# Linear attention: the first tile's keys and values prepared in two PSUM banks in turn, and the first scores ahead of the second tile's projections

### What is the reference?

```
def step(carry, inp):                      # chunk after chunk, causal
    s_kv, s_k = carry
    qc, kc, vc = inp
    kv_c = jnp.einsum('bhcd,bhce->bhcde', kc, vc)
    kv_scan = jnp.cumsum(kv_c, axis=2)
    out = jnp.einsum('bhcd,bhde->bhce', qc, s_kv) + jnp.einsum('bhcd,bhcde->bhce', qc, kv_scan)
    norm = jnp.sum(qc * s_k[:, :, None, :], axis=-1, keepdims=True) + jnp.sum(qc * jnp.cumsum(kc, axis=2), axis=-1, keepdims=True)
    out = out / jnp.maximum(norm, EPS)
...
glob = chunked_causal_linear_attention(q, k, v, chunk=chunk_size)
for lvl in range(num_levels):              # 4 levels, blocks of 2, 4, 8, 16 tokens
    block = 2 ** (lvl + 1)
    k_lvl = causal_block_mean(k, block) @ haar_Wk[lvl].T
    v_lvl = causal_block_mean(v, block) @ haar_Wv[lvl].T
    glob = glob + scale_w[lvl] * chunked_causal_linear_attention(q, k_lvl, v_lvl, chunk=chunk_size)
```

### Which lines change?

For tile 0 the seven steps write two banks in turn, the even ones bank 6, the odd ones bank 7; all other tiles use bank 7 as before. Bank 6 is free there, since the local attention's output in it has been read and the first scores come later. With two banks a step waits for the copy of the step two before it, and for what it reads. Step 6 waits for the copies of the values from step 4, since these too must have left bank 6. And `scores(0, 0)`, which stood behind the three projections of tile 1, stands ahead of them.

```diff
+        KEYBANK = (6, 7)
+
         def prep_pe(e, j, i):
-            bank = PS[:, 7, :]
+            bank = PS[:, KEYBANK[j > 0 or i % 2], :]
             h = htile(j)
             if j == 0 and i == 0:
                 e.wait_ge(b_w5, 2)
-            if i == 0 and j > 0:
+            if j == 0:
+                if i in (2, 3, 4):
+                    e.wait_ge(d_kvw, i - 1)
+                elif i >= 5:
+                    e.wait_ge(d_e, i - 4)
+                if i == 6:
+                    e.wait_ge(d_v9, 2)
+            elif i == 0:
                 e.wait_ge(d_v9, 4 * j)
             elif i in (1, 2, 3):
                 e.wait_ge(d_kvw, 3 * j + i)
             elif i in (4, 5, 6):
                 e.wait_ge(d_e, 3 * j + i - 3)
-            if i == 5:
+            if i == 5 and j > 0:
                 e.wait_ge(d_v9, 4 * j + 2)
...
         def prep_act(e, j):
...
-                bank = PS[:, 7, :]
+                bank = PS[:, KEYBANK[j > 0 or i % 2], :]
...
             e.wait_ge(d_v9, 4)
+            scores(0, 0)
             for i in range(3):
                 prep_pe(e, 1, i)
-            scores(0, 0)
```

### What did one profiled run look like?

One profiled execution on the slowest core, in us unless ns is written; L12 is line 12 of the kernel. 1 busy time (PEld: TensorE's weight loads), 2 busy tenths in 40 slices (PEclk: granted clock), 3 DMA queues, 4 the chain that ended last, 5 costly groups with the idle time before them and its releaser, 6 DMA issues.

```text
span 911.1 us, 24216 instructions
## 1 busy us (share of the span) xinstructions
PE 622.1 (68%) x10274; PEld 456.5 (50%) x10274; DVE 626.0 (69%) x1248; ACT 381.2 (42%) x905; POOL 313.2 (34%) x324
## 2 busy tenths in 40 slices
PE   3899999599999999999987889894200000000676
PEld 1588887366766777676766555474100000000665
DVE  6277875056766675676727553468999999998776
ACT  2566766333333343333223211236655454544134
POOL 6465655001001000100130001203588788787310
PEclk9999999789999999999998599997555555555587
DMA  5100000000000000000000022000000000000001
GB/s 190 21 7 13 14 15 13 2 2 3 4 14 3 3 14 3 3 3 3 4 3 1 1 51 44 1 1 2 0 0 0 0 0 1 0 0 0 2 1 47
DMA packets 8076, 11.14 MB, mean 12 GB/s; under 512 B 1296, under 2 KB 5648, under 8 KB 7840
## 3 DMA queue, kind: packets, MB, share of 16 engines
q1 hardware_dynamic: 7968, 9.60, 4.0%
HBM read 6.41 MB, written 1.08 MB: 8 GB/s over the span
## 4 chain that ended last, share of the span: by engine, by line
PE 55%; DVE 17%; issue 17%; POOL 6%; ACT 4%; DMA 1%; SPq 0%; POOLq 0%; DVEq 0%; ACTq 0%
PE PS L582 8%; PE PS L453 6%; PE PS L555 4%; PE PS L357 4%; PE PS L345 4%; PE PS L331 4%; PE PS L727 3%; PE PS L574 2%; PE PS L455 2%; PE PS L460 2%; POOL arena L1164 2%; PE PS L740 2%; PE PS L295 2%; PE PS L741 2%; DVE arena L633 1%
## 5 line engine op out<-in xcount | busy, mean ns | idle before, releaser
L644 DVE TENSOR_TENSOR arena<-PS,C 128x512 f32<-128x512 f32 x160 | 102.7, 684 | 95.3 <-PE PS L555 95.3
L944 PE MATMUL PS<-arena 64*64 64x8 f32 x112 | 8.4, 256 | 196.7 <-DVE arena L1329 192.7
L1061 ACT ACTIVATE arena<-arena 128x128 f32<-128x128 f32 x256 | 81.8, 390 | 94.7 <-DVE arena L1285 94.7
L944 PEld LDWEIGHTS PS<-arena 64*64 64x64 f32 x112 | 7.1, 213 | 199.4 <-DVE arena L1297 194.2
L697 POOL TENSOR_TENSOR arena<-arena 128x256 f32<-128x256 f32 x16 | 11.7, 731 | 273.8 <-DVE arena L664 273.8
L582 PEld LDWEIGHTS PS<-arena 128*64 128x64 f32 x2560 | 86.1, 137 | 32.2 <-issue 18.1
L582 PE MATMUL PS<-arena 128*64 128x18 f32 x2560 | 92.5, 211 | 0.0
L1147 POOL TENSOR_TENSOR arena<-arena 128x1024 f32<-128x1024 f32 x32 | 75.1, 2348 | 42.1 <-DVE arena L1285 42.1
L419 POOL TENSOR_TENSOR arena<-arena 128x512 f32<-128x512 f32 x64 | 66.5, 1039 | 53.1 <-DVE arena L402 50.5
L393 DVE TENSOR_TENSOR arena<-PS,C 128x512 f32<-128x512 f32 x64 | 43.8, 686 | 23.9 <-PE PS L331 23.9
L555 PE MATMUL PS<-arena 32*64 32x256 f32 x1280 | 55.7, 404 | 0.7 <-DVE arena L644 0.7
(11 more groups left out here) (254 smaller groups left out, 1505.2 us busy)
## 6 DMA issues: line engine op xcount, KB each, us to landing
W<-wpack SPq DMA_DIRECT2D x1, 2532.5 KB, 10.4
arena<-arena SPq DMA_DIRECT2D x128, 16.0 KB
arena<-carry_in SPq DMA_DIRECT2D x4, 512.0 KB, 7.9
X<-x SPq DMA_DIRECT2D x4, 256.0 KB, 3.8
out<-X SPq DMA_DIRECT2D x4, 256.0 KB, 2.3
C<-cpack SPq DMA_DIRECT2D x1, 529.0 KB, 5.7
wk<-wkT SPq DMA_DIRECT2D x1, 64.0 KB, 10.4
wv<-wvT SPq DMA_DIRECT2D x1, 64.0 KB, 10.6
```

The source lines that it names most:

```text
L644: e.tensor_tensor(AT[n % 4].rearrange("p (b h t) -> p b h t", b=2, h=4), PS[:, b0:b0 + 2, 0:256].rearrange("p b (h t) -> p b h t", h=4), t ...
L1061: e.activation(Ra[:, cols], Rs[(t - 1) % 4][:, cols], ACT.Copy, scale=alp[:, t, h:h + 1]).then_inc(l_Ra, 1)
```

### How fast was the old version?

| | us |
|---|---|
| median of three runs | 911.82 |
| lowest and highest of them | 909.96 and 911.89 |
| profiled execution | 912.98 |
| its span in the profile | 911.1 |

### What was expected?

PE bounds the loop; the start is bound by PE and ACT taking turns on one bank. Two banks 6.5 plus clock 1.7 gives 8.2 us off the 911.82 us median: 903.6 us, range 900.7 to 906.3.

### Did it help?

Faster: a run takes 0.83% less time than it did.

The changed kernel took 904.11 us (median of 11 runs), the kernel before 911.82 us. The ratio is 0.9917, with a 95% interval from 0.9898 to 0.9936: 0.8% faster. Measured again on another chip, beside some of the experiments, it had 904.88 us and 0.9914 (0.9883 to 0.9945). Three executions far longer than all others (1103.28 us of the kernel before, here; 1525.21 of banks only and 3109.95 of the kernel before, in the experiments) count in the medians alone, and without its one banks only has a median of 907.27 us instead of 907.76. The forecast was 903.6 us, between 900.7 and 906.3.

The account below looks back on a forecast made before the run.

Parts of the forecast that it names:

- The seven steps of tile 0: Start of the linear attention: two banks let steps overlap ACT's copies, last copy ends at 170.90 instead of 177.44, 6.54 us gained.
- the stated upper end of 6.8: Tile 0's steps: largest gain in us, if ACT's instructions overlap by 0.1 at each of three joints.
- 6.54 less 1.4: Tile 0's steps: of the 6.54 us gain, 1.4 is the lower clock under steps 5 and 6, the rest waits.
- A third bank: Tile 0's steps: would bring nearly nothing, since ACT is hardly idle from 163.10 on.
- The place of the scores: First scores ahead of tile 1's projections: worth nothing on the path, at a cost of 0 or 0.2 us.
- The clock: Tile 1's scores, projections and state: between 0 and 3.4 us gained if the clock falls less, middle 1.7 taken.
- the copy's 0.2: Tile 1's third projection: its copy, covered by the state alone, costs 0.2 us at the upper clock (0.50 against 0.69).
- The clock staying up for the whole stretch: Rival, start of the linear attention: clock never falls, 6.5 + 3.4 = 9.9 us gained, 901.9 us; chance 0.18.
- Banks in turn: Rival, tile 0: short idle times between alternating banks lower the clock already at 164, gain 3.8 us, 908.0 us; chance 0.06.
- The slower case: Rival: lower clock reaches into the loop; over its first 60 us, 16 us lost, 921 us; chance 0.02.
- In the sum nothing was to be lost behind the loop: After the loop: the kernel's end is tied to no absolute time, so nothing gives the gain back.

Follow-up runs that it names:

- banks only: The change without the moved scores: two banks for tile 0, first scores behind tile 1's projections as before; 907.76 us, again 905.54 us.
- clock held: Useless matmuls put in PE's idle times around tile 0 and tile 1's projections; kernel before 907.79 us, the change 901.67 us, two banks alone 905.39 us.
- scores only: The kernel before with one bank, only the first scores moved ahead of tile 1's projections; 912.49 us, ratio 0.9990.
- fillers: Useless matmuls added to the change, 14 ahead of the first scores, 5 and 3 between tile 1's projections; 901.67 us, again 901.89 us.
- the three kernels that fill the gap: The change with tile 1's projections ahead of the first scores: alone 898.41 us, with three banks 900.26, with useless matmuls ending the local attention 898.92.
- the gap filled: The change with tile 1's three projections moved ahead of the first scores, the first two writing banks 2 and 3; 898.41 us, ratio 0.9838.

### Why was the prediction right?

**The seven steps of tile 0.** Forecast 9.04 us from step 0 to the last copy (161.86 to 170.90), measured 8.72 in the change's profiles. The gain was 6.9 us with the clock's part in it, against 6.54, and just above the stated upper end of 6.8. The sum is right in its build: each step starts when the row named for it ends. It took 0.3 us too much, mostly for ACT: two of the three joints between its blocks overlap, by 0.11 and 0.12 us, about as the upper bound had estimated for each of three. In the changed kernel they are:

```profile
163.48 0.59 ACT L507 ACTIVATE arena<-PS 128x512 f32<-128x512 f32 x1
163.96 0.39 ACT L506 ACTIVATE arena<-PS 128x256 f32<-128x256 f32 x1
...
166.00 0.49 ACT L507 ACTIVATE arena<-PS 128x384 f32<-128x384 f32 x1
166.37 0.30 ACT L516 ACTIVATE arena<-arena 64x128 f32<-64x128 f32 x1
```

With the clock held, the bank is worth 5.4 us; the forecast had put 6.54 less 1.4, which is 5.1.

**A third bank.** Wrong. The forecast called ACT hardly idle from the first copy on, but by its own times ACT has nothing to do from 164.30 at the latest, when the copy of step 1 is over, to 164.87, when PE ends step 2. A third bank closes this hole of 0.6 us. Nothing in the forecast time hung on this.

**The place of the scores.** Forecast: worth nothing on the path, and 0 or 0.2 us of cost. The traces agree: scores only has 0.9990, and with the clock held the cost is 0.16 us (8.14 and 7.98), the wait of 0.19 in front of L471. What the traces don't explain is the medians: in all three comparisons with two banks, two of them with both kernels on one chip, the kernel with the scores ahead is the faster one, 904.1 and 907.3, 904.9 and 905.5, 901.9 and 905.4 us. The intervals of the ratios overlap in each pair. Pooled, the change has 904.5 us in 18 runs and banks only 906.4 in 21. No single comparison is clear of the spread. That the scores, as dense work directly ahead of the sparse projections, make a long stretch at the lower clock rarer would fit the first two, and was only argued; the third speaks against it, since in its two profiles fillers keep the clock up through this very stretch, with either order. No execution at the long end of the spread was profiled, so it stays open whether the place of the scores is worth something that the profiled executions don't show. What is shown is that it is worth nothing with one bank and nothing in the profiles.

**The clock.** The forecast took the middle of 0 and 3.4 us, 1.7. In the change's two profiles it gave 1.63 and 1.67 us between the last copy and the first values (11.95 to 10.32 and 10.28), and the fillers bring a further 2.2. The two ends were well placed too: the range from 7.98 (clock held, scores behind) to 11.95 is 4.0 us, against the 3.6 forecast without the copy's 0.2. The 0.3 us too little lie in the state up to the first values: the forecast took 3.31 us from a later tile, with the clock held it lasts 2.99 (176.48 to 179.47). That the middle came out was luck as much as reason, since the moment at which the clock changes differs from one execution to the next: with two banks and no fillers it fell 10.2 to 10.5 us behind step 0 in three profiles, and 9.1 us behind it in a fourth. The whole sum of 8.2 us lies between the 8.5 of the rows and the 7.7 of the medians; where the medians lose the 0.8 us is not shown.

**The profiled execution against the median.** It was right to go by the median and not by the 912.98 us of the profile, which lies 1.2 us above it: its clock was low at 44.9 and again at 157.5 us, which together moved step 0 from about 159.2 to 161.9.

**The rivals.** The clock staying up for the whole stretch did not happen in the change's profiles, and does in those with fillers. The idle time of 2.02 us is shorter than the one that the Trainium skill (TensorE: Matmul & The Clock Gate, section "Why this matters for your kernels") names as harmful, and the clock fell 1.3 us after it, so the trace speaks against this rule a second time. Banks in turn did not bring the clock down early: it stands at 1.00 in the window from 159.1 to 168.1, with PE at 6.16 of 9.00 us. So the swinging that the Trainium skill tells of (same page, section "A second HAM failure mode: psum-queue depth-cycling") isn't seen here. The slower case, a low clock in the loop, did not occur: the loop takes 271.5 us in every one of the profiles, to within 0.1 us.

**What gave something back.** In the sum nothing was to be lost behind the loop, and for the change this holds (449.4 and 449.7 us against 450.2). For the three kernels that fill the gap it doesn't: 453.3, 453.0 and 453.2 us. In their profiles the clock falls right behind the loop, at 449.2 to 450.4 us, under the first transposes of the gate, where the change keeps it until 473.2. The windows of the 20.2 us from about the end of the closing matmuls on, of the change and then of the gap filled:

```profile
451.80:472.00 20.20, 16.39 (x275) 10.76 (x272) 1.17 (x6) 7.99 (x11) 6.48 (x10) 1.00 0.01 2
```

```profile
445.30:465.50 20.20, 17.96 (x275) 11.74 (x273) 0.00 (x0) 7.61 (x10) 6.49 (x10) 0.92 0.01 2
```

The same 275 matmuls are busy 17.96 instead of 16.39 us, at a mean clock of 0.92. Later stretches differ too. Why it comes in three profiles of three with the gap filled and in none of the others was not tried and stays open.

### What carries over to other kernels?

Where one engine writes a PSUM bank and another empties it in turn, write the sequence out with each step's own end and each wait, step by step; it gave 9.0 us for a measured 8.7. Look then at what is left idle, and move work that depends on nothing there, into banks that are free at that moment: the three projections in the remaining gap brought 4.2 us with the clock held, where the second bank brought 5.4. Where a start-up stretch is sparse, price the two clock levels apart from the waits, and treat the difference as a range.

### What did the runs show that had not been expected?

The same code ran under different clock patterns, and a profile shows one: two profiles of banks only have the first values 10.42 and 11.81 us behind the last copy, and step 0 at 159.3 and 162.7 us. Fourteen small matmuls in an idle time of 2 us, eight more in two of 0.7 and 0.5 us, gained 2.2 us by the clock alone in the rows, at a cost of nothing that the rows show; yet banks only with the same fillers has a median of 905.4 us, hardly below its 905.5 and 907.3 without them. A large part of the scatter ahead of the changed code came from a stretch over 100 us earlier, where the clock was at 0.50 for 3.4 to 6.8 us in seven profiles and for none in seven others. And a kernel that is ahead by 6.4 us at the start of the loop can lose 3.7 us behind it without any changed instruction there.
